# The attention's last products span by span, and the end of the edges in groups of five blocks

## The diff under test

Three things move.

First, the work on the indices of last edges goes from the start of `end_edges` to the start of `end_attention`, with its three PE products, the 20 small operations of DVE and the iota of POOL. What later code needs of it (last, straddle, has, and the indices as integers) is kept in two new tiles, `ends` and `ends_idx`, that live through the program.

Second, in `end_attention` the transposes, the copies to xT, the products, the copies out of PSUM and the stores run by spans of four blocks. The banks of PSUM are used in turn, two for transposes and two pairs for products. ACT copies the products of spans 0, 2, 4 and 6 and DVE those of 1, 3 and 5. Each span has a store of its own.

Third, in `end_edges` POOL starts with the two small gathers and goes on with the 25 row gathers, which count on five semaphores, five blocks each. DVE does the work behind the shifts, up to the sums of squares of the normalisation, in five groups of five blocks (320 columns); two of its operations stand ahead of each group's wait.

The diff, cut to its core; the lines that it takes out stand in the functions above:

```diff
+        def keep(i, copy):
+            b0, b1 = blocks_of(i)
+            for q in range(min(2, b1 - b0)):
+                n = len(range(b0 + q, b1, 2))
+                src = pb[:, 2 + 2 * (i % 2):2 + 2 * (i % 2) + n, q * 3 * F:(q + 1) * 3 * F]
+                copy(k["w1x"][:, b0 + q:b1:2, :], src[:, :, 0:F])
+                last = copy(w23[:, b0 + q:b1:2, :].rearrange("p b (f c) -> p b c f", c=2),
+                            src[:, :, F:3 * F].rearrange("p b (c f) -> p b c f", c=2))
+            return last
...
+                for i in range(NS):
+                    b0, b1 = blocks_of(i)
+                    sp.wait_ge(kept[i % 2], i // 2 + 1)
+                    sp.dma_start(d["w23"].rearrange("(b p) f -> p b f", p=P)[:, b0:b1, :], w23[:, b0:b1, :])\
+                      .then_inc(stored, 16)
+                sp.wait_ge(stored, 16 * NS)
...
+                dve.wait_ge(degs, 1)
+                then(V.memset(zf[:, :], 0.0))
+                then(V.tensor_copy(e2, pe_[:, NBK:2 * NBK]))
...
+                then(V.tensor_copy(k["ends_idx"][:, 0:NBK], e1))
...
+                then(V.tensor_reduce(there[:, :], e2, AX.X, ALU.add), "there")
+                dve.wait_ge(iotad, 1)
+                then(V.tensor_copy(plane[:, :], planei[:, :]))
+                dve.wait_ge(summed, 1)
+                then(TS(there[:, :], pe_[:, 2 * NBK:2 * NBK + 1], -MID, 0.0, ALU.add, ALU.max))
+                then(TT(plane[:, :], plane[:, :], there[:, :], ALU.add))
+                then(V.tensor_copy(k["ends_idx"][:, NBK:NBK + 1], plane[:, :]))
                 dve.wait_ge(back, 1)
...
+                for i in range(1, NS, 2):
+                    dve.wait_ge(prod, i + 1)
+                    keep(i, V.tensor_copy).then_inc(kept[1], 1)
...
+                def evacuate(i):
+                    a, w = SPANS[i]
+                    act.wait_ge(turned, i + 1)
+                    nc.scalar.copy(xT[:, a:a + w], pb[0:F, i % 2, 0:w]).then_inc(evac, 1)
+                evacuate(0)
+                for i in range(NS):
+                    if i + 1 < NS:
+                        evacuate(i + 1)
+                    if i % 2 == 0:
+                        act.wait_ge(prod, i + 1)
+                        keep(i, nc.scalar.copy).then_inc(kept[0], 1)
             @block.tensor
             def _(pe):
+                nc.tensor.matmul(pe_[:, 0:NBK], k["upper"][:, :], deg[:, :], start=True, stop=True)
+                nc.tensor.matmul(pe_[:, NBK:2 * NBK], k["ones"][:, :], deg[:, :], start=True, stop=True).then_inc(degs, 1)
                 back_blocks(pe, nc, k, pb, k["sums"], W65, back)
+                pe.wait_ge(dsem, steps["dve"]["there"])
+                nc.tensor.matmul(pe_[:, 2 * NBK:2 * NBK + 1], k["ones"][:, :], there[:, :],
+                                 start=True, stop=True).then_inc(summed, 1)
                 pe.wait_ge(dsem, steps["dve"]["x"])
...
+                def turn(i):
+                    b0, b1 = blocks_of(i)
+                    if i >= 2:
+                        pe.wait_ge(evac, i - 1)
+                    for b in range(b0, b1):
+                        last = nc.tensor.transpose(pb[0:F, i % 2, (b - b0) * P:(b - b0 + 1) * P], x[:, b, :],
+                                                   k["ident"][:, :])
+                    last.then_inc(turned, 1)
+                def product(i):
+                    b0, b1 = blocks_of(i)
+                    pe.wait_ge(evac, i + 1)
+                    if i >= 2:
+                        pe.wait_ge(kept[i % 2], i // 2)
+                    for b in range(b0, b1):
+                        last = nc.tensor.matmul(pb[:, 2 + 2 * (i % 2) + (b - b0) // 2, (b % 2) * 3 * F:(b % 2 + 1) * 3 * F],
                                                 xT[:, b * P:(b + 1) * P], w123[:, :], start=True, stop=True)
                     last.then_inc(prod, 1)
+                turn(0)
+                pe.wait_ge(loaded, 48)
+                for i in range(NS):
+                    if i + 1 < NS:
+                        turn(i + 1)
+                    product(i)
...
                 dve.wait_ge(asem, 2)
                 then(TT(b_[:, :, :], b_[:, :, :], spread(stra), ALU.mult))
...
+                for g in range(NBK // FIVE):
+                    gs = slice(FIVE * g, FIVE * g + FIVE)
+                    s0, s1 = (r[:, gs, i * F:(i + 1) * F] for i in range(2))
+                    z0, z1 = (mid[:, i * F:(i + 1) * F].unsqueeze(1).to_broadcast([P, FIVE, F]) for i in range(2))
+                    mg, ag, bg, lg_, xg = m[:, gs, :], a[:, gs, :], b_[:, gs, :], l2[:, gs, :], x[:, gs, :]
+                    t1g, t2g = t1[:, gs], t2[:, gs]
+                    then(TT(lg_, bg, z0, ALU.mult))
+                    then(TT(bg, bg, z1, ALU.mult))
+                    dve.wait_ge(gathered[g], 16 * FIVE)
+                    then(TT(mg, s0, ag, ALU.mult))
+                    then(TT(mg, mg, lg_, ALU.add))
+                    then(V.reciprocal(mg, mg))
+                    then(TT(mg, mg, spread(has[:, gs]), ALU.mult))
+                    then(TT(ag, ag, s1, ALU.mult))
+                    then(TT(ag, ag, bg, ALU.add))
+                    then(TT(ag, ag, mg, ALU.mult))
+                    then(TT(xg, xg, ag, ALU.add))
+                    then(V.tensor_reduce(t1g, xg, AX.X, ALU.add))
+                    then(TS(t1g, t1g, 1 / F, None, ALU.mult))
+                    then(TT(xg, xg, spread(t1g), ALU.subtract))
+                    then(TT(ag, xg, xg, ALU.mult))
+                    then(V.tensor_reduce(t2g, ag, AX.X, ALU.add))
+                then(TS(t2, t2, 1 / F, LN_EPS, ALU.mult, ALU.add), "var")
...
+                for got_, plane_ in ((tops, "top_plane"), (lasts, "lg_plane")):
+                    pool.indirect_dma_start(got_[:, 0:1], None,
+                                            d[plane_].rearrange("p (e o) -> (p e) o", o=1),
+                                            bass.IndirectOffsetOnAxis(ap=spot, axis=0)).then_inc(top_got, 16)
                 for b in range(NBK):
                     pool.indirect_dma_start(r[:, b, :], None, d["rows"],
...
+                                            bass.IndirectOffsetOnAxis(ap=idx[:, b:b + 1], axis=0))\
+                        .then_inc(gathered[b // FIVE], 16)
```

More of the change, by code:

```diff
@@ L484, in spread @@
 def spread(col, w=F):
-    return col.unsqueeze(2).to_broadcast([P, NBK, w])
+    return col.unsqueeze(2).to_broadcast([P, col.shape[1], w])
 def turn_blocks(pe, nc, k, psum, nodes, width, last_sem):
@@ L1640, in end_attention @@
         den, nr, t1, t2 = (col[:, i, :] for i in range(4))
-        pb = ps("ea_pb", [P, 7, BANK])
[L1642 to L1645, removed]
-        steps = {}
-        NROUND = -(-NBK // 14)
+        ecol = sb("ea_ends_col", [P, 4, NBK])
+        cum, first, e1, e2 = (ecol[:, i, :] for i in range(4))
+        zf = sb("ea_zf", [P, NBK])
+        planei = sb("ea_plane_i", [P, 1], I32)
+        plane = sb("ea_plane", [P, 1])
+        there = sb("ea_there", [P, 1])
+        pb = ps("ea_pb", [P, 7, BANK])
+        pe_ = ps("ea_ends_p", [P, BANK])
+        back, dsem, asem, loaded, turned, evac, prod, stored, degs, summed, iotad = (
+            sem(f"ea_{x}") for x in ("back", "dve", "act", "loaded", "turned", "evac", "prod", "stored", "degs",
+                                     "summed", "iotad"))
+        kept = [sem(f"ea_kept_by_{x}") for x in ("scalar", "vector")]
+        x, deg = k["x"], k["deg"]
+        last_, stra, has = (k["ends"][:, i, :] for i in range(3))
+        MID = float(EP // 2)
+        steps = {}
+        NS = len(SPANS)
+        blocks_of = lambda i: (4 * i, min(NBK, 4 * i + 4))
+        def keep(i, copy):
[7 more added lines that the diff above has]
+            return last
         with nc.Block() as block:
@@ L2120, in end_edges @@
         sb, ps, sem = tools(nc, ctx)
-        col = sb("ee_col", [P, 10, NBK])
-        cum, last_, first, stra, has, idf, t1, t2, nr, tot = (col[:, i, :] for i in range(10))
-        idx = sb("ee_idx", [P, NBK], I32)
+        col = sb("ee_col", [P, 3, NBK])
+        t1, t2, nr = (col[:, i, :] for i in range(3))
+        stra, has = (k["ends"][:, i, :] for i in (1, 2))
+        idx, spot = k["ends_idx"][:, 0:NBK], k["ends_idx"][:, NBK:NBK + 1]
         mid = sb("ee_mid", [P, ROW])
@@ L2138, in end_edges @@
         both = sb("ee_both", [P, 2, F])
[L2139 to L2142, removed]
+        pp = ps("ee_pp", [P, BANK])
+        dsem, asem, loaded, spread_tops = (sem(f"ee_{x}") for x in ("dve", "act", "loaded", "spread_tops"))
+        gathered = [sem(f"ee_gathered{g}", pool_dma=True) for g in range(NBK // FIVE)]
         top_got = sem("ee_top_got", pool_dma=True)
-        x, w1, deg = k["x"], k["w1x"], k["deg"]
-        MID = float(EP // 2)
+        x, w1 = k["x"], k["w1x"]
         steps = {}
@@ L2187, in _ @@
                 dve.wait_ge(spread_tops, 1)
-                then(V.tensor_copy(both[:, :, :].rearrange("p a f -> p (a f)"), pp[:, 3, 0:2 * F]))
```

(4 more changed lines are left out.)

103 lines of the change are left out of this document (18 added, 85 removed).

## The computation

```python
h_prime = h_prime / e_rowsum[:, None]
return jax.nn.elu(h_prime)                       # end of the second layer
...
w1 = features @ W1                               # features is x after the second layer
w2 = features @ W2
w3 = features @ W3
logits = w1[target] - w2[source] + d
seg_max = jax.ops.segment_max(logits, target, num_segments=m)
e = jnp.exp(logits - seg_max[target])
denom = jax.ops.segment_sum(e, target, num_segments=m)
a = e / denom[target]
out = jax.ops.segment_sum(a * (w3[source] + d), target, num_segments=m)
...
x = _layernorm(x + _L1_gnn_ref(x, ...))
x = _layernorm(x + _L2_gnn_ref(src, dst, x, ...))
```

## The kernel as it stood

| what | us |
|---|---|
| median of 3 runs | 3010.53 (3007.77 to 3011.53) |
| the profiled execution | 2996.25, its span 2994.5 |
| attention's end, first instruction to that of the next block | 1497.9 to 1559.4 |
| edges' end, likewise | 2689.1 to 2772.1 |
| busy over the span | DVE 2220.2, PE 1861.0, ACT 1823.8, POOL 996.1 |

### Profiler output for the unedited kernel

How to read it: one execution, slowest core, us unless ns; L and a number is a source line. 1 busy time by engine, 2 the same in 40 slices (tenths; PEclk the granted TensorE clock), 3 DMA queues, 4 the chain that set the end, 5 groups by cost and what they waited for, 6 DMA issues and landing times. The chain is left out here.

```text
span 2994.5 us, 39181 instructions
## 1 busy us (share of the span) xinstructions
PE 1861.0 (62%) x7030; PEld 998.4 (33%) x7043; DVE 2220.2 (74%) x4641; ACT 1823.8 (61%) x2345; POOL 996.1 (33%) x985
## 2 busy tenths in 40 slices
PE   3465565478777677458846666666666666640746
PEld 1122222233333222122233444344434444430746
DVE  4799999589999587759827777777777777766434
ACT  0166666468888444359827888787888888860010
POOL 1000000000000010023217777777777777753000
PEclk8679879656676799779957777777777777865868
DMA  2134444225454699336515666666666666650716
GB/s 86 38 134 147 148 148 145 96 74 189 165 195 160 251 370 363 150 132 219 197 40 173 194 202 199 194 199 183 202 197 194 194 191 199 201 156 21 276 58 230
DMA packets 303359, 517.07 MB, mean 173 GB/s; under 512 B 40978, under 2 KB 239458, under 8 KB 290458
## 3 DMA queue, kind: packets, MB, share of 16 engines
q1 hardware_dynamic: 269402, 421.04, 40.5%
q0 software_dynamic: 26720, 54.65, 7.6%
q10 hardware_dynamic: 7200, 40.96, 3.5%
HBM read 282.58 MB, written 236.39 MB: 173 GB/s over the span
## 5 line engine op out<-in xcount | busy, mean ns | idle before, releaser
L1805 POOL DMA_INDIRECT es_got<-w,es_idx x808 | 845.1, 1046 | 341.1 <-issue 332.9
L1941 PE MATMUL en_pv<-en_sq,avg 128*128 128x512 f32 x202 | 183.0, 1003 | 351.2 <-ACT en_sq L2048 351.2
L1402 PE MATMUL acc<-src_hot,dst_hot 128*128 128x401 f16 x1008 | 242.6, 396 | 176.5 <-DVE src_hot L1377 160.3
L1377 DVE TENSOR_SCALAR src_hot<-iota,col_key 128x400 f16<-128x400 f16 x1008 | 316.3, 314 | 0.0
L1375 DVE TENSOR_SCALAR dst_hot<-iota_blk,row_key 128x128 f16<-128x128 f16 x1008 | 247.6, 246 | 11.8 <-PE acc L1402 11.3
L812 PE MATMUL pd_dn<-hT,pd_lhs 66*128 66x512 f32 (+1 forms) x350 | 223.6, 815 | 27.9 <-DVE pd_top L915 22.6
L1402 PEld LDWEIGHTS acc<-src_hot,dst_hot 128*128 128x128 f16 x1008 | 110.2, 109 | 309.2 <-issue 270.8
L2005 DVE TENSOR_TENSOR es_lg<-es_dn,es_w2p 128x512 f32<-128x512 f32 x101 | 69.5, 688 | 190.0 <-PE es_w2p L1897 183.8
L2076 ACT COPY es_rows<-es_rp 128x512 f32<-128x512 f32 x202 | 118.2, 585 | 148.7 <-PE es_rp L1923 146.7
L1068 PE MATMUL ns_acc<-ns_w,ns_val 128*65 128x512 f32 (+1 forms) x350 | 160.0, 609 | 70.6 <-DVE ns_w L1028 70.6
L1431 ACT COPY cbuf<-acc 128x401 f32<-128x401 f32 x200 | 98.4, 492 | 147.9 <-PE acc L1402 114.9
(11 more groups left out here) (499 smaller groups left out, 4684.3 us busy)
## 6 DMA issues: line engine op xcount, KB each, us to landing
rows<-es_rows SPq DMA_DIRECT2D x202, 256.0 KB, 2.7
counts_part<-cbuf SPq DMA_DIRECT2D x50, 800.0 KB, 3.7
near<-pd_out SPq DMA_DIRECT2D x25, 1600.0 KB, 6.2
ns_near<-near SPq DMA_DIRECT2D x25, 1600.0 KB, 9.9
ns_cnt<-counts_part SPq DMA_DIRECT2D x25, 1600.0 KB, 6.7
ss_cnt<-counts_part SPq DMA_DIRECT2D x25, 1600.0 KB, 6.6
n_ct<-turned ACTq DMA_DIRECT2D x50, 800.0 KB, 6.2
lg_plane<-es_lg SPq DMA_DIRECT2D x101, 256.0 KB
```

The source lines that it names most:

```text
L1377: TS(src_hot[:, s, i, 0:PART].unsqueeze(1), k["iota16"][:, 0:PART].unsqueeze(1), k["col_key"][:, bass.ds(BATCH * b + i, 1)], None, ALU.is_ ...
L1402: last = nc.tensor.matmul(flat[:, bass.ds(places[i], PART + 1)], dst_hot[:, s, i, :], src_hot[:, s, i, 0:PART + 1], start=False, stop=Fals ...
L1805: pool.indirect_dma_start(got[:, s, t, half * 2 * F:(half + 1) * 2 * F], None, d["w23"], bass.IndirectOffsetOnAxis(ap=idx[:, s, half, t:t ...
L1941: nc.tensor.matmul(pv[:, :], avg[:, :], sq[:, :], start=True, stop=True).then_inc(var, 1)
```

## On the chip

Run time went down by 0.58%.

The changed kernel takes 2988.11 us, the median of 7 runs (2983.24 to 2995.98), against 3007.77 us of the kernel before in runs beside it (2999.89 to 3011.53). The ratio is 0.9942, with a 95% interval of 0.9923 to 0.9960: 0.6% faster, 12 to 23 us. The forecast was 16.6 us less, 2994 us, with a range of 2984 to 3003 us.

The account below looks back on a forecast made before the run. It took both edited stages to be bound by chains, with no engine busy throughout. Loss 3.0, gain 10.1, loss 0.3 and gain 9.8 us made 16.6 us off the median 3010.53: 2994 us, range 2984 to 3003.

Parts of the forecast that it names:

- 1: chain in front of the attention's end: Attention's end: the index chain placed ahead delays DVE's old first instruction and everything behind it, a loss of 3.0 us.
- 2: spans: Attention's end: transposes, copies, products and stores span by span overlap PE with the copies, a gain of 10.1 us.
- 3: four more semaphores: Attention's end: POOL clears 13 semaphores instead of 9, putting off the loop's gathers, a loss of 0.3 us.
- 4: edges' end: Edges' end: earlier gathers and five groups let DVE work while rows arrive, a gain of 9.8 us.
- The tail: Attention's end after the last product: copies 0.7 us, store issues 0.4, landing 2.7, barrier 0.4.
- the signs that the prediction named: Both stages: attention's end 6 to 8 us shorter, edges' end 9 to 11, 320-wide operations 0.47 to 0.51 us, among others.
- signs of being wrong: DVE gaps or longer operations beside gathers, a group over 10.5 us, or the unedited loop not at its 1130 us.
- rival C: Edges' end: small operations dearer or last rows late, 6 to 8.5 us of gain lost, 3000 to 3002.5 us; chance 0.12.
- Rival A: Whole kernel: the forecast itself, 2994 us, by its small terms 2989 to 2999; chance 0.70.
- Rival B: Attention's end: PE's clock rises in the interleaved stretch, about 9 us less, 2985 us; chance 0.12.
- Rival D: Edges' end: DVE waits for POOL's gathers at the shared port, losing 20.7 to 27.5 us, 3014.6 to 3021.4; chance 0.06.

Follow-up runs that it names:

- the repeats: Kernel before and changed kernel profiled again, unedited: loop 1129.3 us before; 1131.2 and 1126.4 us changed.
- the pairs: Changed kernel with transposes and products by pairs of spans (turn two, multiply two): attention's end 54.5 us against 55.7.

## Afterwards

### Why the prediction was right

By its own steps, the profile of before against that of after:

| step | forecast | measured |
|---|---|---|
| 1: chain in front of the attention's end | +3.0 | +3.0 (5.77 - 2.76) |
| 2: spans | -10.1 | -8.85 (27.89 us from PE's start to the next block, for 36.74) |
| 3: four more semaphores | +0.3 | +0.25 at the loop's first gather; in the loop's length not to be told |
| 4: edges' end | -9.8 | -8.9 |
| sum | -16.6 | -14.5 |

Steps 1 and 4 rest on the same idea: what one instruction takes is read from the same instruction elsewhere or from a line through two widths. The five groups were to take 46.25 us and took 46.30. The 0.9 us that step 4 lacks are 0.3 us of a later start (POOL's first gather came 4.0 us into the stage, I had 3.7) and 0.5 us between DVE's start and the groups. In the two later profiles of the changed kernel the stage is 73.7 us long, 9.3 us shorter.

Step 2 had two errors that partly cancel. I let PE wait 0.6 us for ACT's second copy, but `product(0)` waits for the first alone (evac at 1); and I left out the changes between transposes and products, 1.8 us, and took the transposes 0.4 us too short. The tail was right in its sum: 3.9 us for 4.2.

So the mechanism held and each part was close, with a gain 2.1 us too large in the sum. The times say less than the steps: the medians differ by 19.7 us, more than forecast, while the steps gave less. The difference is within what the stretches that the change does not edit vary by, so how near 2988.11 us lies to 2994 us is in part luck.

Of the signs that the prediction named, three were missed narrowly in the first profile: the attention's end was 5.8 us shorter for 6 to 8, the edges' end 8.9 for 9 to 11, and two 320-wide operations took 0.56 us for at most 0.51. Two of its signs of being wrong showed: DVE has a few longer operations beside gathers (some 0.6 us, below), and the loop ran 1124.3 us, which the repeats show to be chance. One chance is wrong by the prediction's own figures: all of rival C, 3000 to 3002.5 us, is more than 6 us faster than 3010.53, so A, B and C give 0.94 for faster, not 0.89.

Rival A held in its parts; 2988.11 us lies just outside its 2989 to 2999. Rival B fell, by the clock and not by the time, which lies between its 2985 and A's 2994: the clock stayed at 0.50 through all of the interleaved stretch, although four transposes stand in each turn. Rival C fell: no 320-wide operation was dearer than the line by more than 0.07 us, and no row was late. Rival D is wrong in size and not wholly in kind. DVE's operations beside gathers are mostly of usual length, but a few are longer: 0.44 us for 0.25 (2692.85), 0.56 for 0.49 twice, and a gap of 0.14 us ahead of 2694.68; some 0.6 us in the stage, against the 20.7 us of the rule taken in full. The prediction read that POOL yields and DVE does not. Where DVE is first, POOL yields: beside the full-width operation of 2694.68 a gather grows from 0.94 to 2.50 us. Where the gather is first, operations of DVE with two inputs are not held: L2253 starts 0.57 us into the gather of 2713.94 and takes its usual 0.49 us. But the one operation that was longer by 0.19 us, L2226 with one input and a column of factors, starts 0.52 us into the gather of 2692.33 and ends 0.02 us after it, as if held to its end:

```profile
2692.33 0.94 POOL L2281 DMA_INDIRECT ee_r<-rows,ends_idx  x1 [0.30 <-issue]
...
2694.68 1.83 DVE L2231 TENSOR_TENSOR ee_l<-w1x,ee_both 128x1600 f32<-128x1600 f32 x1
...
2713.94 0.94 POOL L2281 DMA_INDIRECT ee_r<-rows,ends_idx  x1 [0.30 <-issue]
...
2714.51 0.49 DVE L2253 TENSOR_TENSOR ee_a<-ee_a,ee_b 128x320 f32<-128x320 f32 x1
```

The profiles of the pairs and of the kernels with one and with three groups show the same (0.41 to 0.45 us, from 0.52 to 0.56 us into a gather); in the others it starts 0.30 to 0.43 us into a gather and takes about 0.25 us. What the gather does in its later part no run shows. The Trainium skill (SBUF — State Buffer, "SBUF: two separate sides") has the shared pair of ports held for the whole instruction by whichever starts first, for a DVE operation in a two-port mode, or with two inputs in SBUF against a GpSimd operation that reads SBUF. This trace agrees where DVE is first (2.50 us), and not for two-input operations that start inside a gather (0.49 us, as without one).

### What to carry to other kernels

Divide a run of full-width operations only as finely as the arrival of its inputs asks: here each further group costs 2.9 us of fixed parts, five groups gained 6 us over one, and three gained another 6. Other divisions were not tried. An index or address that depends on early data can be worked out in any stage in which its engine waits; put where the engine is on the path, it cost its full length here (3.0 us), and behind the last thing that the path needs it cost nothing. When a stage's end is a store, cutting it by spans turns its landing (7.1 us here) into that of the last pieces (2.3 to 2.5 us).

### What was not expected of the hardware

PE's clock rose in the middle of 25 transposes in one profile of the kernel before and only at their end in the other (4.30 against 5.36 us), with the same instructions ahead. A change between transposes and products costs 0.14 to 0.20 us, by two estimates. And an unedited loop of 1130 us, paced by 808 gathers as far as the trace tells, varies by 15 us from one execution to the next, as much as the whole gain, and the stretch ahead of it by 20 us: stages, not spans, show a change of this size.
